# Routed experts in 47 tiles of 128 tokens, weights as the moving operand, high halves cast by the DMA

**Trace summary.** The page is one execution under the profiler, slowest core; times in us unless marked ns, Lnnn a source line. Parts: engine busy times, 40 slices in busy tenths (PEclk is TensorE's granted clock), DMA queues, the critical chain, the costliest instruction groups (busy, mean ns, idle before and its releaser), DMA issues. The chain is left out here.

```text
span 1814.5 us, 35394 instructions
## 1 busy us (share of the span) xinstructions
PE 1482.0 (82%) x9974; PEld 874.6 (48%) x9974; DVE 1337.7 (74%) x2373; ACT 1066.0 (59%) x1917; POOL 738.2 (41%) x605
## 2 busy tenths in 40 slices
PE   5969773997799999414899999999999998706777
PEld 2534372443677777312455555555555555403322
DVE  6987657786677777672688778777877877486698
ACT  3756653322555555123777776777687777344685
POOL 1017775600555555465564346435543533022000
PEclk9769955999899999756899999999999999957988
DMA  4139711723677777442465555555655555300111
GB/s 168 48 116 351 261 70 42 283 93 117 240 286 280 285 288 271 142 115 76 82 129 122 104 99 122 127 99 101 139 111 101 103 104 105 70 41 0 46 47 46
DMA packets 338347, 246.36 MB, mean 136 GB/s; under 512 B 277745, under 2 KB 290033, under 8 KB 332658
## 3 DMA queue, kind: packets, MB, share of 16 engines
q1 hardware_dynamic: 319122, 155.56, 33.8%
q0 software_dynamic: 10736, 73.93, 10.7%
q10 hardware_dynamic: 8432, 16.25, 2.3%
HBM read 125.10 MB, written 53.48 MB: 98 GB/s over the span
## 5 line engine op out<-in xcount | busy, mean ns | idle before, releaser
L1842 ACT ACTIVATE att_prob<-att_s,att_low 128x512 f32<-128x512 f32 x256 | 184.3, 720 | 166.7 <-DVE att_low L1907 166.1
L1916 DVE SCALAR_TENSOR_TENSOR att_p<-att_prob,att_inv,att_p 128x512 bf16<-128x512 f32 x256 | 230.1, 899 | 5.7 <-ACT att_p L1849 1.8
L1907 DVE CUSTOM_DVE_ANT_0 att_s<-att_bank_s,att_nmask 128x512 f32<-128x512 f32 x256 | 175.5, 686 | 57.9 <-PE att_bank_s L1745 55.6
L1759 PE MATMUL att_bank_o<-att_pT,att_V_hi 128*128 128x128 bf16 x2048 | 200.9, 220 | 2.4 <-DMA att_pT<-att_p 2.4
L1759 PEld LDWEIGHTS att_bank_o<-att_pT,att_V_hi 128*128 (+1 forms) x2048 | 169.0, 98 | 62.6 <-DMA att_pT<-att_p 3.4
L1759 PE MATMUL att_bank_o<-att_pT,att_V_lo 128*128 128x128 bf16 x1024 | 186.6, 220 | 0.0
L1849 ACT ACTIVATE att_p<-att_prob,att_inv 128x512 bf16<-128x512 f32 x256 | 181.0, 707 | 0.4 <-DVE att_inv L1912 0.4
L1996 POOL TENSOR_TENSOR att_q_lo<-att_qf,att_q_hi 128x512 bf16<-128x512 f32 x64 | 74.5, 1165 | 255.8 <-ACT att_q_hi L1836 255.7
L1213 POOL TENSOR_TENSOR routed_w_lo<-routed_w_f,routed_w_hi 128x2048 bf16<-128x2048 f32 x31 | 126.3, 4074 | 20.8 <-ACT routed_w_hi L1075 19.9
L1156 DVE TENSOR_TENSOR routed_hid_lo<-routed_hid,routed_hid_hi 128x256 bf16<-128x256 f32 x62 | 99.6, 1607 | 29.5 <-ACT routed_hid_hi L1097 28.9
L1724 PE MATMUL att_bank_q<-xnT_hi,att_wq_hi 128*128 (+1 forms) x256 | 99.0, 387 | 18.8 <-POOL att_wq_lo L2033 18.7
(11 more groups left out here) (315 smaller groups left out, 4194.1 us busy)
## 6 DMA issues: line engine op xcount, KB each, us to landing
slot_rows<-kv_zeros SPq DMA_DIRECT2D x31, 512.0 KB, 7.5
routed_xr<-slot_rows SPq DMA_DIRECT2D x31, 512.0 KB, 4.0
slot_out<-routed_y ACTq DMA_DIRECT2D x31, 512.0 KB, 2.8
ff<-w_ff SPq DMA_DIRECT2D x16, 512.0 KB, 5.8
shared_ff<-w_ff SPq DMA_DIRECT2D x32, 256.0 KB, 3.8
X<-x SPq DMA_DIRECT2D x4, 1024.0 KB, 8.9
wkv_v<-ctx_t SPq DMA_DIRECT2D x16, 256.0 KB, 2.6
w_ff<-shared_ff SPq DMA_DIRECT2D x32, 128.0 KB, 1.7
```

The source lines that it names most:

```text
L1759: ins = pe.matmul(bank_o[h % 2][:, i * P:(i + 1) * P], V[a][:, it % 2 * TPB + k, :], pT[N % SLOTS_P][:, c * TPB + k, :], start=(k == 0 and ...
L1842: act.activation(prob[N % SLOTS_P][:, :], s[N % SLOTS_S][:, :], ACT.Exp, scale=-1.0, bias=low[:, N:N + 1], accum_out=total[:, N:N + 1]).th ...
L1907: dve.tensor_tensor_reduce(s[N % SLOTS_S][:, :], bank_s[N % 2][:, :], nmask[:, N % TPB, :], 1.0, 3.0e38, ALU.add, ALU.min, low[:, N:N + 1] ...
L1916: dve.scalar_tensor_tensor(p[N % SLOTS_P][:, 1, :], prob[N % SLOTS_P][:, :], inv[:, N:N + 1], p[N % SLOTS_P][:, 0, :], ALU.mult, ALU.subtr ...
```

**Timings so far.**

| what | before |
|---|---|
| median time | 1815.74 us |
| profiled execution, its own time | 1816.24 us |
| its span | 1814.5 us |
| PE busy | 1482.0 us (82%) |
| DVE busy | 1337.7 us (74%) |
| ACT busy | 1066.0 us (59%) |
| POOL busy | 738.2 us (41%) |
| routed stage: first load of rows issued, last matmul in | 444.4 us, the stretch 730 to 750 us |
| PE busy in 444 to 470 us, granted clock | 9.09 us of 26, 0.61 |
| PE busy in 560 to 590 us, granted clock | 28.68 us of 30, 1.00 |
| DMA share in 560 to 590 us | 0.76 |
| PE busy in 730 to 750 us | 17.44 us of 20 |
| combine stage: PE busy in 750 to 790 us | 0 |

**Reference program.**

```python
def _swiglu(x, wg, wu, wd):
    return jax.nn.silu(x @ wg) * (x @ wu) @ wd
shared = _swiglu(x, wg_s, wu_s, wd_s) * RATIO
affinity = jax.nn.sigmoid(jnp.einsum('bsh,eh->bse', x, centroids))
biased = affinity + gate_bias                      # E = 16 experts, H = 512, I = 256
_, top_idx = jax.lax.top_k(biased, K)              # K = 2
top_aff = jnp.take_along_axis(affinity, top_idx, axis=-1)
weights = top_aff / (top_aff.sum(-1, keepdims=True) + EPS)
mask = (jax.nn.one_hot(top_idx, E, dtype=x.dtype) * weights[..., None]).sum(-2)
routed = jnp.zeros_like(x)
for e in range(E):
    routed = routed + mask[..., e:e + 1] * _swiglu(x, wg[e], wu[e], wd[e])
return shared + routed
```

**Modification.** The tile becomes 128 slots, so that 47 tiles hold all pairs. The weights are fetched once for each run (an expert's group of tiles) instead of once for each tile, into eight slots of split weights; a fetch waits only for the run eight before it. TensorE finds the weights of a tile by a run number, four of them packed into one register load. The rows come transposed by the DMA, and the hidden rows too, which now have tokens on the partitions: gate and up are one bank of 512 columns, with the weights moving. For runs 1 to 15 the high half is read from HBM a second time by a DMA that casts f32 to bf16, and GpSimd does both subtractions. The weights of the first run are loaded during the shared stage. ScalarE copies the result out of PSUM instead of VectorE. The table that is cleared beforehand shrinks with the slots, and is cleared in pieces of 128 rows.

```diff
-SLOTS = 256
-SUB = SLOTS // P
+SLOTS = P
+RUN_SLOTS = 8
 TILES_R = (2 * TOK + E_ROUTED * (SLOTS - 1)) // SLOTS
+PACK = 4
+PACKS = (TILES_R + PACK - 1) // PACK
...
@@ stage_shared
+                row = pool.value_load(run_row[0:1, 0:1], min_val=0, max_val=(E_ROUTED - 1) * P)
+                pool.dma_start(w_first[:, :], w_table[bass.ds(row, P), :]).then_inc(first_loaded, 16)
...
@@ stage_routed, SyncE
+                def load(q, j):
+                    sp.dma_start_transpose(xT[j][:, :, :], slot_rows[bass.ds((DEEP * q + j) * SLOTS, SLOTS), :]
+                                           ).then_inc(x_loaded[j], 16)
+
+                def hidden(q, j):
+                    sp.wait_ge(y_ready, DEEP * q + j + 1)
+                    sp.sem_inc(sp_turn, 1)
+                    sp.wait_ge(lo_ready, DEEP * q + j + 1 + 2)
+                    sp.sem_inc(sp_turn, 1)
+                    sp.dma_start_transpose(hidT[j][:, :, :], hid_p[j][:, :]).then_inc(hidT_loaded[j], 16)
+
+                def turn_of(q, j):
+                    hidden(q - 1, j)
+                    sp.wait_ge(gate_up_done, DEEP * q + j + 1)
+                    sp.sem_inc(sp_turn, 1)
+                    load(q, j)
...
@@ stage_routed, TensorE
+                def gate_up_of(q, j, pack):
+                    at = at_of(pack, j)
+                    pe.wait_ge(x_loaded[j], 16 * q + 16)
+                    pe.wait_ge(hid_ready, DEEP * q + j + 1)
+                    pe.wait_ge(dn_ready, run_of(pack, j) + 1)
+                    for k in range(KC):
+                        for a, b in ((0, 0), (0, 1), (1, 0)):
+                            ins = pe.matmul(gate_up[j % 2][:, :], xT[j][:, b * KC + k, :],
+                                            w[a][:, bass.ds(at + k * 2 * F_EXP, 2 * F_EXP)],
+                                            start=(k == 0 and a + b == 0), stop=(k == KC - 1 and a == 1))
+                    ins.then_inc(gate_up_done, 1)
+
+                def down(q, j, pack):
+                    at = at_of(pack, j)
+                    pe.wait_ge(hidT_loaded[j], 16 * q + 16)
+                    pe.wait_ge(y_copied, DEEP * q + j + 1)
                     for f in range(FC):
+                        for a, b in ((0, 0), (1, 0), (0, 1)):
+                            ins = pe.matmul(py[j % 2][:, :], hidT[j][:, a * FC + f, :],
+                                            w[b][:, bass.ds(at + GU + f * C, C)], start=(f == 0 and a + b == 0),
+                                            stop=(f == FC - 1 and b == 1))
+                    ins.then_inc(y_ready, 1)
...
+                with pe.Fori(1, FULL) as q:
+                    before, now = packed(q - 1), packed(q)
+                    for j in range(DEEP):
+                        down(q - 1, j, before)
+                        gate_up_of(q, j, now)
...
@@ stage_routed, ScalarE
+                def turn_of(q, j):
+                    if not (isinstance(q, int) and q == 0):
+                        copy_out(q - 1, j)
+                    silu(q, j)
+                    hidden_high(q, j)
...
@@ stage_routed, VectorE
+                def turn_of(q, j):
+                    dve.wait_ge(g_ready, DEEP * q + j + 1)
+                    dve.tensor_tensor(hid[j % 2][:, :], hid[j % 2][:, :], gate_up[j % 2][:, F_EXP:],
+                                      ALU.mult).then_inc(hid_ready, 1)
+                    dve.wait_ge(hi_ready, DEEP * q + j + 1)
+                    dve.tensor_tensor(hid_p[j][:, F_EXP:], hid[j % 2][:, :], hid_p[j][:, 0:F_EXP],
                                       ALU.subtract).then_inc(lo_ready, 1)
...
@@ stage_routed, GpSimd
+                def fetch(run):
+                    row = row_of(run)
+                    pool.dma_start(w_f[run % 2][:, :], w_table[bass.ds(row, P), :]).then_inc(w_loaded[run % 2], 16)
+
+                def fetch_high(run):
+                    if run >= RUN_SLOTS:
+                        end = pool.value_load(run_end[0:1, run - RUN_SLOTS:run - RUN_SLOTS + 1],
+                                              min_val=0, max_val=TILES_R)
+                        pool.wait_ge(y_ready, end + DEEP)
+                        pool.sem_inc(pool_turn, 1)
+                    row = row_of(run)
+                    gu_at, dn_at = place(run)
+                    pool.dma_start(w[0][:, gu_at.start:dn_at.stop], w_table[bass.ds(row, P), :]
+                                   ).then_inc(hi_loaded[run % 2], 16)
+
+                def low(run):
+                    gu_at, dn_at = place(run)
+                    pool.wait_ge(w_loaded[run % 2], 16 * ((run + 1) // 2))
+                    pool.wait_ge(hi_loaded[run % 2], 16 * ((run + 1) // 2))
+                    pool.tensor_tensor(w[1][:, gu_at], w_f[run % 2][:, 0:GU], w[0][:, gu_at], ALU.subtract
+                                       ).then_inc(gu_ready, 1)
+                    pool.tensor_tensor(w[1][:, dn_at], w_f[run % 2][:, GU:], w[0][:, dn_at], ALU.subtract
+                                       ).then_inc(dn_ready, 1)
+
+                fetch(1)
+                fetch_high(1)
+                pool.wait_ge(gu_ready, 1)
+                pool.wait_ge(dn_ready, 1)
+                fetch(2)
+                for run in range(1, E_ROUTED):
+                    if run + 1 < E_ROUTED:
+                        fetch_high(run + 1)
+                    low(run)
+                    if run + 2 < E_ROUTED:
+                        pool.wait_ge(gu_ready, run + 1)
+                        pool.wait_ge(dn_ready, run + 1)
+                        fetch(run + 2)
...
@@ stage_kv
-    Z_TILES = 2
+    Z_TILES = 1
     Z_ROWS = Z_TILES * P
-    Z_STEP = 8
+    Z_STEP = 12
```

More of the change, by code:

```diff
@@ L527, in ln_transpose, with stage_route @@
     return vector, tensor, scalar, gpsimd, aff_ready
-SLOTS = 256
-SUB = SLOTS // P
+SLOTS = P
+RUN_SLOTS = 8
 TILES_R = (2 * TOK + E_ROUTED * (SLOTS - 1)) // SLOTS
+PACK = 4
+PACKS = (TILES_R + PACK - 1) // PACK
 W_ROW = KC * 2 * F_EXP + FC * C
 GU = KC * 2 * F_EXP
-def stage_route(nc, X, xnT, rows, share, slot, w_rows, ident, centroids, gate_bias, ff_part, scales, inv_w, gu, dn,
+def stage_route(nc, X, xnT, rows, share, slot, plan, ident, centroids, gate_bias, ff_part, scales, inv_w, gu, dn,
                 w_gate_up, w_down):
@@ L558, in stage_route @@
         tile_no = m.sb("tile_no", [P, TILES_R, E_ROUTED], F32)
-        row_no = m.sb("row_no", [P, TILES_R], F32)
+        run_no = m.sb("run_no", [P, E_ROUTED, E_ROUTED], F32)
+        any_tile = m.sb("any_tile", [P, E_ROUTED], F32)
+        runs_end = m.sb("runs_end", [P, E_ROUTED], F32)
+        run_f = [m.sb(f"run_f{i}", [P, E_ROUTED], F32) for i in range(2)]
+        last_run = m.sb("last_run", [P, 1], F32)
+        unused = m.sb("unused", [P, 1], F32)
+        at_last = m.sb("at_last", [P, E_ROUTED], F32)
+        power = m.sb("power", [P, PACKS * PACK], F32)
+        pack_f = m.sb("pack_f", [P, PACKS], F32)
         earlier = m.sb("earlier", [P, P], BF16)
@@ L649, in _ @@
                 dve.memset(one_row[:, :], 1.0).then_inc(step, 1)
+                dve.memset(owner[:, :], 0.0).then_inc(step, 1)
+                for j in range(PACK):
+                    dve.memset(power[:, :].rearrange("p (q j) -> p q j", j=PACK)[:, :, j:j + 1], float(E_ROUTED ** j)
+                               ).then_inc(step, 1)
                 vector(dve)
                 done = Steps(dve, step)
-                done.n = 2
+                done.n = 3 + PACK
                 dve.wait_ge(loaded, 32)
@@ new lines, in _ @@
+                done.mark(dve.tensor_scalar(at_last[:, :], run_no[:, :, 0], runs_end[:, E_ROUTED - 1:], unused[:, 0:1],
+                                            ALU.is_equal, ALU.mult))
+                done.wait()
+                done.mark(dve.tensor_tensor(owner[:, :], owner[:, :], power[:, :], ALU.mult))
+                done.mark(dve.tensor_tensor(picked[0][:, :, :], biased[:, :, :], expert_no[:, :, :], ALU.mult))
+                done.mark(dve.tensor_tensor(picked[1][:, :, :], biased[:, :, :],
+                                            tiles_end[:, :].unsqueeze(1).to_broadcast(square), ALU.mult))
@@ new lines, in _ @@
+                done.wait()
+                done.mark(dve.tensor_reduce(pack_f[:, :], owner[:, :].rearrange("p (q j) -> p q j", j=PACK), AX.X, ALU.add))
+                for i in range(2):
+                    done.mark(dve.tensor_reduce(run_f[i][:, :], picked[i][:, :, :], AX.X, ALU.add))
+                done.wait()
+                done.mark(dve.tensor_copy(plan["tile_pack"][:, :], pack_f[:, :]))
+                done.mark(dve.tensor_scalar(plan["run_row"][:, :], run_f[0][:, :], float(P), None, ALU.mult))
@@ L735, in _ @@
+                done.mark(dve.tensor_tensor(run_f[1][:, :], run_f[1][:, :], at_last[:, :], ALU.add))
+                done.wait()
+                done.mark(dve.tensor_copy(plan["run_end"][:, :], run_f[1][:, :]))
                 dve.wait_ge(all_ready, 1)
@@ L750, in stage_norm, with stage_shared @@
             block.gpsimd(gpsimd)
```

(139 more changed lines are left out.)

178 lines of the change are left out of this document (42 added, 136 removed).

**After the run.** Slower: a run takes 3.6% more time than it did.

The kernel became slower: 1900.61 us in the median (four runs, 1872.21 to 1922.51) against 1815.68 us, a ratio of 1.0355 (95% interval 1.0281 to 1.0429). The forecast was 1768 us.

The account below looks back on a forecast made before the run. DMA engines bound the routed stage: 113 us weights, 32 us stores and 100 us transposes make 245 us, with some 8 us to start 253 us, 51 less; the longer route plan gives back 3 us: 1768 us, range 1715 to 1815 us.

Parts of the forecast that it names:

- the sum of DMA times: Routed stage: DMA engines bound it, weight loads 113 us, half stores 32 us and transposes 100 us, 245 us together.
- the price of the transposes: Routed stage: a transposed block of 128 by 1024 takes at most 1.42 us, 100 us for rows and hidden rows.
- The casting load was priced: Routed stage, weight loads: each casting load costs like a plain one, 3.77 us of all 16 engines.
- the rival: Routed stage: casting loads cost twice (57 us more), transposes wait behind weight packets, TensorE's clock falls; about 1835 us; slower 0.14.
- a tile in 3.9 us: Routed stage, TensorE: a tile of 128 needs 18 matmuls of 512 columns, 3.9 us.
- the routed plan: Route plan before the routed stage: the longer plan gives back about 3 us.
- TensorE's 182 us: Routed stage: 47 tiles need 182 us of TensorE, neared if queued transposes pack more tightly, for 1715 us.

**Why the prediction was wrong.**

**The main cause.** The change reads the weights a second time, and issues the two loads of a run together beside the transposing loads; under that mix the DMA engines hold each other. The 256-byte transposing packets, 18 ns each when free, seem to advance in step on all engines, and a weight row that one engine takes in between lasts 0.46 to 0.47 us, which is how long the transposing packets beside it then last. Over the routed stage 2862 of 72192 transposing packets took over 200 ns, and the sum of all rose to 218 us of all 16 engines from the 102 us that they take with half the weight loads. In the profiled execution TensorE waited 154 us for transposed rows. With the second reading of the weights undone alone (GpSimd casts instead, 2.77 us a run) the kernel took 1758.6 us; with the change 1900.6 us (1872 to 1923); before 1815.7 us.

**It is the second load, not the cast.** With the casting loads replaced by plain ones of the same rows it took 1880 us; with the casting loads alone, the f32 loads left out, 1762 us; with both kinds but without transposes, 1760 us. Number and overlap both count, and neither alone explains the loss:

| weight loads beside all transposes | issued singly | two together |
|---|---|---|
| 15 | 1758.6 us | 1797.5 us |
| 30 | 1830.8 us | 1900.6 us (the change) |

Twice the loads cost 72 us, pairing them 39 us, both 142 us. Against 1880.0 us, the mean of the two faster runs of the change, it is 121 us, so the two effects may do no more than add up (111 us). In the run with 30 single loads some of the 72 us is waiting for weights that come one after the other, so the shares are rough. With the rows loaded plainly, and only the hidden rows, a third of the blocks, transposed, nearly the whole loss was left (1872 us), then mostly in the plain packets behind the transposes.

**The step that failed** was the sum of DMA times: 113 us for 30 weight loads, 32 us for the stores and 100 us for the transposes, 245 us for the stage. It took the price of the transposes from a stage where hardly any weights moved and that of the weight loads from one without transposes, and added them, as if an engine's time were used up by bytes alone. Measured over the stage, the transposes took 218 us instead of 100, the weights 148 us instead of 113, the stores 38 us instead of 32; the sum is 404 us, in a stage of 406 us. That the two agree so closely is partly chance, for these packet times contain waiting and overlap on an engine (the shares added up to 1.15 between 500 and 530 us).

**The price of the transposes was right where they ran undisturbed.** At the end of the stage, with no weights being loaded, a tile passed every 3.9 us, and with 15 weight loads the transposes summed to 102 us. So 1.42 us for a block was no error; that it would hold in any company was.

**The casting load was priced rightly, and the rival blamed it wrongly.** A cast packet of 6 KB written took 473 ns, a plain one of 12 KB 460 ns: a casting load costs like the f32 load of the rows that it reads. The slower way named in the prediction had a doubled price of the cast and transposes that wait behind weight packets while TensorE falls to its lower clock, for 1835 us. The first half did not happen. The second did: TensorE was granted 0.56 of full speed from 500 to 530 us, where it was busy 5.2 us of 30. It had 57 us for the cast, which leaves some 10 us for the hold and the clock (1768 + 57 = 1825 us), though the second reading cost 121 to 142 us without any price of the cast; and at 0.14 the chance of a slower time was low.

**The rest of the forecast held.** TensorE does a tile in 3.9 us, the routed plan cost 5 us instead of 3, and with GpSimd casting the kernel took 1758.6 us with a routed stage of 235 us; its DMA time by the same prices is 15 x 3.77 + 32 + 100 = 189 us, and TensorE's 182 us. So even there some 50 us stand beyond the sum, in holds and at the start.

**What stays open.** That transposing packets advance in step is read from the records of the packets, and no experiment took the step away by itself. Smaller weight packets were tried only for the second reading: there part of the holds became as short as the packets, 234 ns, and the time stayed at 1880 us. Why plain row loads are held behind transposes, and why the engines work off their weights together in one run and apart in another, is not known; the latter may be behind the spread from 1872 to 1923 us.

**What to carry to other kernels.**

A DMA transpose is a chain of many small packets, 1024 for a block of 128 by 1024, spread over the engines, so price it by what else is queued there, not by its own time in a quiet stage: here the same blocks took 102 us or 218 us. Keep large loads beside it few, and one at a time; reading the weights a second time spared GpSimd 15 casts of 2.77 us, 42 us for which TensorE shows no wait where GpSimd makes them, and cost 121 to 142 us. When the profile shows DMA engines busy at a third of their usual GB/s (98 from 500 to 530 us, against 240 to 288 before the change), look for a queue that holds another before you blame bytes or the kind of load.

**What the runs showed of the hardware.**

- Beside weight loads one DMA_TRANSPOSE of 128 by 1024 bf16 took up to 26.68 us on SyncE's queue and 58.8 us to land; alone it took 1.24 us and 3.0 us.
- A transposing packet of 256 bytes took 18 ns in the median, and 466 to 499 or some 950 ns while another engine moved a weight row, that is, one or two weight packets. Beside weight packets of 234 ns, 1119 transposing packets took 220 to 280 ns, where 62 did without such packets.
- Plain packets of 2 KB on a queue that also held transposes were held beside 30 weight loads: 707 of 6016 took over 200 ns, against 144 with no transpose on the queue.
- A DMA packet that casts 3072 f32 to bf16 took 473 ns, as long as the plain one that reads the same 12 KB (460 ns); a plain packet of 6 KB took 234 ns. What is read sets the time of a cast, not what is written.
- The shares of the DMA queues added up to 1.15 of 16 engines between 500 and 530 us at 98 GB/s: the packet times of two queues overlap on one engine, and a share near or above 1 is no sign of throughput.
